# A graph network on one core: list compares on another engine, and the node work of a chunk over twelve message steps

**Profiler page.** How to read it: one execution, slowest core, us unless ns; L and a number is a source line. 1 busy time by engine, 2 the same in 40 slices (tenths; PEclk the granted TensorE clock), 3 DMA queues, 4 the chain that set the end, 5 groups by cost and what they waited for, 6 DMA issues and landing times.

```text
span 1993.7 us, 41167 instructions
## 1 busy us (share of the span) xinstructions
PE 1712.2 (86%) x11743; PEld 1347.6 (68%) x11743; DVE 1417.8 (71%) x4292; ACT 948.1 (48%) x1924; POOL 1447.6 (73%) x1440
## 2 busy tenths in 40 slices
PE   4599999898998998889889699899966898999766
PEld 4487777777777777777677476566666666666666
DVE  5667777777677677777767776688956776788544
ACT  1365555555555556555566554444422444444211
POOL 6777777777777777667667477777777577777773
PEclk8799999999999999899999899999988899999977
DMA  6254444444444455555555333333354333334354
GB/s 173 87 146 132 126 133 127 128 126 127 131 128 125 130 161 177 153 150 172 169 162 178 115 102 102 97 97 105 105 143 139 92 96 104 96 96 130 99 173 128
DMA packets 187821, 257.20 MB, mean 129 GB/s; under 512 B 33981, under 2 KB 110738, under 8 KB 187674
## 3 DMA queue, kind: packets, MB, share of 16 engines
q1 hardware_dynamic: 143130, 164.14, 27.6%
q0 software_dynamic: 44544, 91.32, 17.4%
HBM read 222.57 MB, written 32.76 MB: 128 GB/s over the span
## 4 chain that ended last, share of the span: by engine, by line
PE 32%; POOL 19%; issue 17%; DMA 13%; DVE 11%; ACT 4%; DVEq 2%; SPq 0%; POOLq 0%; ACTq 0%
POOL rows L657 18%; DMA rows<-table,idx 11%; PE bank L1271 8%; PE bank L1067 7%; PE bank L1256 3%; PE bank L1100 2%; PE bank L1107 2%; PE bank L1113 2%; PE bank L1022 1%; ACT tw L736 1%; DVE onehot L1433 1%; DVE msg L1576 1%; DVEq L1444 1%; DVE efT L1583 1%; DMA kept_onehots<-onehot 1%
## 5 line engine op out<-in xcount | busy, mean ns | idle before, releaser
L657 POOL DMA_INDIRECT rows<-table,idx x1392 | 1400.9, 1006 | 506.2 <-issue 382.3
L898 ACT CAST abuf<-bank 128x444 bf16<-128x444 f32 (+3 forms) x588 | 268.8, 544 | 280.5 <-PE bank L1256 280.5
L729 ACT ACTIVATE msg<-msg 128x512 f32<-128x512 f32 x196 | 123.9, 632 | 425.5 <-DVE msg L1576 425.2
L1271 PE MATMUL bank<-abuf,x 128*128 128x444 bf16 (+3 forms) x1176 | 321.1, 355 | 0.0
L1500 DVE TENSOR_SCALAR OD<-iota_w,perm_dst 128x112 f16<-128x112 f16 (+14 forms) x1470 | 278.5, 283 | 0.0
L1113 PEld LDWEIGHTS bank<-wn,efT 128*128 128x128 f32 x1568 | 208.2, 193 | 96.3 <-issue 95.8
L1576 DVE TENSOR_TENSOR msg<-bank,rows 128x512 f32<-128x512 f32 x196 | 134.7, 687 | 176.9 <-DMA rows<-table,idx 90.2
L736 ACT ACTIVATE tw<-tsb,cols 128x512 f32<-128x512 f32 x196 | 258.0, 1316 | 0.1
L1494 DVE TENSOR_TENSOR OS<-iota,perm_lo 128x1024 f16<-128x1024 f16 x216 | 189.2, 917 | 71.3 <-PE bank L1256 71.3
L1107 PE MATMUL bank<-h,we 128*128 128x512 f32 x392 | 208.3, 614 | 29.4 <-DVE efT L1583 29.2
L1452 DVE TENSOR_TENSOR sums<-sums,bank 128x256 f32 (+1 forms) x348 | 123.4, 355 | 134.1 <-PE bank L1067 110.2
(11 more groups left out here) (176 smaller groups left out, 2566.3 us busy)
## 6 DMA issues: line engine op xcount, KB each, us to landing
tsb<-in_edge_weight SPq DMA_DIRECT2D x196, 256.0 KB
ea<-in_edge_attr SPq DMA_DIRECT2D x196, 128.0 KB
rows<-table,idx POOLq DMA_INDIRECT x1392
onehot<-kept_onehots SPq DMA_DIRECT2D x76, 256.0 KB
dst_abs<-kept_onehots SPq DMA_DIRECT2D x76, 256.0 KB
kept_onehots<-onehot SPq DMA_DIRECT2D x38, 256.0 KB
kept_onehots<-dst_abs SPq DMA_DIRECT2D x38, 256.0 KB
table<-done_rows SPq DMA_DIRECT2D x19, 448.0 KB, 3.5
```

Source lines behind the costliest of these rows:

```text
L657: nc.gpsimd.indirect_dma_start(rows[:, u, j, :], None, table[ph][:, :], bass.IndirectOffsetOnAxis(ap=idx[:, u, j:j + 1], axis=0)).then_inc ...
L898: last = nc.scalar.copy(abuf[:, n % 2, k, 0:WIDTH[p]], tile_banks[k][:, 0:WIDTH[p]])
L1271: last = nc.tensor.matmul(B[6 + p % 2][:, 0:WIDTH[p]], x3[:, t, part, :] if part < 2 else x3l[:, t, :], abuf[:, n % 2, k, 0:WIDTH[p]], sta ...
```

**Timings so far.**

| what | value |
|---|---|
| median of 3 runs | 1981.81 us (1975.09 to 1985.03) |
| the profiled execution | 1995.49 us, span 1993.7 us |
| PE busy | 1712.2 us (86%) |
| POOL busy | 1447.6 us (73%) |
| DVE busy | 1417.8 us (71%) |
| ACT busy | 948.1 us (48%) |
| granted TensorE clock, mean | 0.951 |

**Computes.**

```python
# first layer, over the edges (the message phase)
ef  = relu(edge_attr @ We1 + be1) @ We2 + be2
ef  = ef * sigmoid(ts @ Wt + bt)
msg = relu(concat([x[src], ef], 1) @ Wn1 + bn1) @ Wn2 + bn2
x   = layernorm(x + (segment_sum(msg, dst) + x))
# then two more layers without edge attributes
h = x
for Wr, br, Wo in layers:                 # relu after the first alone
    agg = segment_sum(h[src], dst) / max(degree, 1)
    h   = agg @ Wr + br + h @ Wo
out = layernorm(x + h)
```

**Patch.** Four things move; no arithmetic changes. The 15 compares that make `MA` and `MC` go from GpSimd to VectorE, around the addition for chunk 5 of the table. The hooks run at all twelve steps of a superblock, and the pieces of a chunk's node work stand further apart (for the chunk of the last eight steps, the last four pieces fall into the steps after the last group). The mask work of VectorE is split into two parts, two steps apart. On SyncE's queue the store of a one-hot comes before the loads of the step, not after them, and the store of the finished rows one step later.

```diff
 # message_steps
-                    if c is not None and h < 2 * U:
+                    if c is not None:
                         hook(c, h)
...
             for k in range(NG, NG + lags):
                 step(k, k % U, k, None)
+                if k < NG + SBL - 2 * U:
+                    hook(NCH - 2, 2 * U + k - NG)
                 last_steps(k)
 # SyncE, sorted_order (the last eight steps likewise)
-                        if h == 10 and c is not None:
+                        if h == SBL - 1 and c is not None:
                             store(0, c, 0)
-                        edges(FIRST_SB + SBL * b + h, h % U, FIRST_SB // U + BR * b + h // U)
                         if c is not None:
                             keep_onehot(FIRST_SB + SBL * b + (h - 2 * U), h % U)
+                        edges(FIRST_SB + SBL * b + h, h % U, FIRST_SB // U + BR * b + h // U)
...
-                    if g == NG - 2 * U + 3:
+                    if g == NG - 2 * U + 5:
                         store(0, NCH - 2, 0)
 # GpSimd
-            pool.wait_ge(s["pool_lists"], 2)
-            for v in range(CA):
-                nc.gpsimd.tensor_scalar(MA[:, :, v, :], l_a[:, 0:NB * BC].rearrange("p (h c) -> p h c", c=16), float(v), None, ALU.is_equal).then_inc(s["pool_lists"], 1)
-            for v in range(CC):
-                nc.gpsimd.tensor_scalar(MC[:, :, v, :], l_c[:, 0:NB * BC].rearrange("p (h c) -> p h c", c=16), float(v), None, ALU.is_equal).then_inc(s["pool_lists"], 1)
 # VectorE
+            dve.wait_ge(s["pool_lists"], 2)
+            for v in range(CA):
+                nc.vector.tensor_scalar(MA[:, :, v, :], l_a[:, 0:NB * BC].rearrange("p (h c) -> p h c", c=16), float(v), None, ALU.is_equal).then_inc(s["list_masks"], 1)
             project(0, 5, 1, 2)
+            for v in range(CC):
+                nc.vector.tensor_scalar(MC[:, :, v, :], l_c[:, 0:NB * BC].rearrange("p (h c) -> p h c", c=16), float(v), None, ALU.is_equal).then_inc(s["list_masks"], 1)
 # ScalarE, message_hook
                     nc.scalar.copy(fm[:, 0, :], acc_a[:, bass.ds(c * CN, CN)])
+                if h == 1:
                     nc.scalar.copy(fm[:, 1, :], degree[:, bass.ds(c * CN, CN)]).then_inc(node[0]["lhs"], 1)
-                if h == 4:
+                if h == 6:
                     deviations(0, c, 0)
-                if h == 5:
+                if h == 7:
                     norm(0, c, 0, 0, False)
-                if h == 6:
+                if h == 8:
                     parts(0, c, 0, "hi")
-                if h == 7:
+                if h == 10:
                     parts(0, c, 0, "mid")
 # TensorE, message_hook
-                if h == 1:
-                    chunk_products(c, 0)
+                if h == 2:
+                    chunk_products(c, 0, (0,))
+                if h == 3:
+                    chunk_products(c, 0, (1,))
 # VectorE, build_late
-                if h == 3:
+                if h == 1:
                     masks(b + 1, 1)
-                if h == 8:
+                if h == 3:
+                    values(b + 1, 1)
+                if h == 7:
                     masks(b + 2, 0)
+                if h == 9:
+                    values(b + 2, 0)
 # VectorE, message_hook
-                if h == 2:
-                    messages_and_x(c, 0, pair(3))
-                if h == 3:
+                if h == 4:
+                    messages_and_x(c, 0, pair(3), BOTH, 2 * c + 1)
+                if h == 5:
                     row_stats(0, c, 0)
-                if h == 4:
+                if h == 6:
                     moments(0, c, 0)
-                if h == 5:
+                if h == 7:
                     norm_scale(0, c, 0, False)
-                if h == 6:
+                if h == 9:
                     parts(0, c, 0, "rest")
-                if h == 7:
+                if h == 11:
                     parts(0, c, 0, "low")
```

More of the change, by code:

```diff
@@ L252, in gnn_program @@
             "link", "passed_SP", "passed_Pool", "passed_PE", "passed_DVE", "passed_Activation", "acc_a_clear", "own_part", "inverse",
-            "build_consts", "pool_lists", "list_bits", "dst_copied", "counted", "cells_done", "summed", "over2_done", "over2_turned",
+            "build_consts", "pool_lists", "list_masks", "list_bits", "dst_copied", "counted", "cells_done", "summed", "over2_done", "over2_turned",
             "oh_mask", "masks_done", "ranked", "run_done", "slots_done", "unit_done", "perm_out", "tile_masks", "tiles_done", "tiles_out",
@@ L266, in gnn_program @@
         node = [{n: sem(f"node{m}_{n}") for n in (
-            "lhs", "product", "added", "stats", "mv", "std", "rstd", "shift", "rows", "rows_v")} for m in range(NPH)]
+            ("lhs", "product", "added", "rows") if m == 1 else
+            ("lhs", "product", "added", "stats", "mv", "std", "rstd", "shift", "rows", "rows_v"))} for m in range(NPH)]
         x_in = [sem(f"x_in{c}") for c in range(NCH)]
@@ L540, in sorted_order @@
                     g = NG - 2 * U + h
+                    keep_onehot(g - 2 * U, g % U)
                     edges(g, g % U, g // U)
-                    keep_onehot(g - 2 * U, g % U)
                 for g in range(NG - 2 * U, NG):
                     keep_onehot(g, g % U)
-                    if g == NG - 2 * U + 3:
+                    if g == NG - 2 * U + 5:
                         store(0, NCH - 2, 0)
@@ L987, in _ @@
             last.then_inc(s["bounds"], 1)
-            pe.wait_ge(s["pool_lists"], 2 + CA + CC)
+            pe.wait_ge(s["list_masks"], CA + CC)
             pe.wait_ge(s["dst_copied"], 1)
@@ L1417, in _ @@
                     last = nc.vector.tensor_tensor(to[:, :, j], frm[:, :, j], B[7][:, h * P:(h + 1) * P], ALU.subtract)
-            dve.wait_ge(s["pool_lists"], 4 + CA + CC)
+            dve.wait_ge(s["pool_lists"], 4)
             hi4, pre4 = (a[:, :].rearrange("p (g j) -> p g j", j=TPG) for a in (l_hi, l_pre))
@@ L1452, in fast_add, with spread_out @@
                 nc.vector.tensor_tensor(o, o, new, ALU.add).then_inc(s["acc_done"], 1)
+            def spread_out(a, b, half):
+                return a[:, bass.ds(b * BC + half * 16, 16)].unsqueeze(1).to_broadcast((P, NT, 16))
             def masks(b, half):
                 wait(dve, s["unit_done"], (b - 1) * GPB + 4 * half + 4)
[L1458 to L1462, removed]
+                nc.vector.tensor_tensor(OH[:, half, :, :], iota_b[:, :, :], spread_out(l_hi, b, half), ALU.is_equal).then_inc(s["oh_mask"], 1)
                 dve.wait_ge(s["oh_mask"], b * 2 + half + 1)
@@ L1465, in masks, with values @@
                     nc.vector.tensor_reduce(OHs[:, half, :, :], OH[:, half, :, :].rearrange("p t (i j) -> p i t j", j=TPG), AX.X, ALU.add)
-                nc.vector.tensor_tensor(SV[:, half, 0, :, :], OH[:, half, :, :], spread_out(l_lo), ALU.mult)
-                nc.vector.tensor_tensor(SV[:, half, 1, :, :], OH[:, half, :, :], spread_out(l_dst), ALU.mult).then_inc(s["masks_done"], 1)
+            def values(b, half):
+                nc.vector.tensor_tensor(SV[:, half, 0, :, :], OH[:, half, :, :], spread_out(l_lo, b, half), ALU.mult)
+                nc.vector.tensor_tensor(SV[:, half, 1, :, :], OH[:, half, :, :], spread_out(l_dst, b, half), ALU.mult).then_inc(s["masks_done"], 1)
             def rank_unit(b, i):
@@ L1523, in build_late @@
                         masks(h // (FIRST_SB - 1), int(h == 3))
+                        values(h // (FIRST_SB - 1), int(h == 3))
                     return
@@ L1526, in build_late @@
                     return
+                if h == 1:
+                    masks(b + 1, 1)
                 if h == 3:
-                    masks(b + 1, 1)
-                if h == 8:
+                    values(b + 1, 1)
+                if h == 7:
                     masks(b + 2, 0)
+                if h == 9:
+                    values(b + 2, 0)
             def all_windows(ph, g):
@@ L1715, in message_hook @@
             def message_hook(c, h):
-                if h == 2:
-                    messages_and_x(c, 0, pair(3))
-                if h == 3:
+                if h == 4:
+                    messages_and_x(c, 0, pair(3), BOTH, 2 * c + 1)
+                if h == 5:
                     row_stats(0, c, 0)
-                if h == 4:
+                if h == 6:
                     moments(0, c, 0)
-                if h == 5:
+                if h == 7:
                     norm_scale(0, c, 0, False)
-                if h == 6:
+                if h == 9:
                     parts(0, c, 0, "rest")
-                if h == 7:
+                if h == 11:
                     parts(0, c, 0, "low")
             def last_messages(t):
-                messages_and_x(NCH - 1, 1, pair(3), (t,), NCH - 1 + t)
+                messages_and_x(NCH - 1, 1, pair(3), (t,), 2 * (NCH - 1) + t)
                 row_stats(0, NCH - 1 + t, 1, (t,))
```

**Outcome.** Faster: a run takes 2.8% less time than it did.

| | before | after |
|---|---|---|
| median | 1980.7 us (1975.09 to 1985.03, 4 runs) | 1926.11 us (1923.97 to 1927.07, 4 runs) |
| ratio to before, 95% interval | | 0.9724 (0.9698 to 0.9751) |
| profiled execution | 1995.49 us | 1923.97 us |

The account below looks back on a forecast made before the run. The prediction took GpSimd's gathers to pace the message phase, with waiting as the loss beside node work. Sum: 1981.8 - 8 (prologue) - 24 (node work) + 2 (drain) = about 1952 us, range 1930 to 1971.

Parts of the forecast that it names:

- What bounds the kernel: Message phase: GpSimd's gathers set the pace; with node work 0.74 us a step are lost to waiting, no engine being full.
- Half of the 50 us back: Message steps with node work: of about 50 us lost to waiting over 68 steps, 24 us come back.
- About 8 us: Prologue: compares moved to VectorE at 0.35 to 0.5 us each let gathers start some 8 us earlier, and this stays.
- 2 us lost: Drain: 2 us lost where the last pieces of chunk 5 share it with the last chunk.
- The strongest way to the other side: Prologue compares take GpSimd's 1.4 us on VectorE and spread steps win nothing: about 1990 us; chance of slower 0.03.
- The later layers keep their time: Layers after the message phase studied here: no change in time, so no term in the sum.

**Why the prediction named the right mechanism and too small a gain.**

The forecast was 30 us (8 in the prologue, 24 in the steps with node work, less 2 in the drain), and 54.6 us came. The main cause is that the message steps with node work returned to the pace of GpSimd's gathers: 60 of them (groups 132 to 192) took 346.9 us before and 307.6 us after, by the traces. The second cause is the prologue: the first group came 14.8 us earlier.

- **What bounds the kernel: right.** It was said that gathers pace the message phase and that the loss with node work is waiting. One more memset on GpSimd for each group, which adds some 0.17 us to a turn of four gathers, lengthened a step by 0.26 us without node work and 0.18 us with it. Four gathers issued 1.25 us apart are 5.0 us of a step of 5.1 us, so GpSimd has almost no reserve to make up what it loses by waiting. It lost 42.4 us in these 60 steps before, and 4.9 us after.
- **"Half of the 50 us back": the term that was mis-sized most.** It was said that 0.74 us a step, or 50 us over the 68 steps with node work, were lost to waiting, and that half would come back, put at 24 us. Nearly all came back: 43.9 us from group 120 on, 39.3 us of them in the 60 steps. The reasons given for half were that TensorE stays nine tenths busy and that the turn of the loop still costs. TensorE then ran 94% busy at the gathers' pace; a busy share under 100% was no limit. The turn of the loop (the branch back at the end of a superblock) still stops VectorE for up to 3.5 us, 13.8 us in the 60 steps, but GpSimd no longer waits because of it. The reading that fits is that the four buffers of gathered rows cover one such stop, and did not cover it together with the other waits of a superblock of twelve steps; waits then do not add up as costs, and removing enough of them removes the whole loss. No run changed the number of buffers, so this part is argued and not shown.
- **Which waits.** With the node work put back in eight steps the 60 steps took 24.5 us more, with the stores of one-hots put back behind the loads 8.6 us more (a difference that the whole kernel's time, 1932.7 us, does not show clear of noise), with the masks in one piece 0.7 us less. With only the four pieces that split the rows into bf16 parts kept a step apart, and the rest of the node work crowded as before, 17.9 of the 24.5 us came back and the kernel took 1926.3 us. So it was these four pieces, handed between ScalarE and VectorE within one step, more than the crowding of the others. VectorE's waits for them, 18.9 us with the node work in eight steps, were gone. That the step between engines did it, and not that four pieces stand over four steps instead of two, is the likelier reading and was not tested apart. In the timeline of the kernel before, VectorE stands still for 3.17 us, because ScalarE makes the part after its sigmoid of the same step:

```profile
967.45 1.30 ACT L736 ACTIVATE tw<-tsb,cols 128x512 f32<-128x512 f32 x1
968.64 0.93 ACT L774 CAST x<-done_rows 128x896 f32 x1
...
969.72 1.09 DVE L1636 TENSOR_TENSOR nm<-done_rows,x 128x896 f32<-128x896 f32 x1 [3.17 <-ACT x L774]
```

- **"About 8 us" for the prologue: too small, for two reasons.** The compares were priced at 0.35 to 0.5 us, after a compare of two tensors (784 elements, 0.57 us); they took 0.28 us each by their mean and 3.1 us in all, as neighbours overlap. The page "VectorE: DVE Perf Modes" of the Trainium skill (section "The perf-mode tier table") lists a `tensor_scalar` on bf16 in SBUF at 4x and a `tensor_tensor` at 2x only. The trace, whose compares are on f16, agrees in the direction: 0.58 ns an element for the compare with a scalar (0.28 us) and 0.73 ns for that of two tensors (0.57 us). The two durations do not give the factors. Second, the gain was read from the start of the gathers, put at 8 us; they started 11.9 us earlier, behind the stored table and no longer behind the compares. But four groups of gathers fill the buffers, and then GpSimd waits for the first group to be consumed: 5.56 us before, 3.33 us after. What sets the start is the flag that the prologue writes, which came 15.5 us earlier (70.24 to 54.75 us), with TensorE's first step behind it (71.53 to 56.04 us). About 1 us of this lies ahead of the compares and is no effect of theirs. With the compares alone on VectorE the kernel took 1962.4 us, a ratio of 0.9901 to the kernel before, and its first group came 14.3 us earlier.
- **"2 us lost" in the drain, where the last pieces of chunk 5 now stand: right,** 1.4 us in the trace of the kernel after (11.6 to 13.1 us from group 192 to 195); other kernels with pieces there lost 2 to 4 us.
- **The strongest way to the other side,** compares as slow on VectorE as on GpSimd, did not come: 0.28 us each on VectorE against 1.4 us on GpSimd.
- **"The later layers keep their time": nothing speaks against it.** From the last group's addition to the end it was 876.4 us in the profiled execution before and 868.7 us in that after, but 857.7 to 870.2 us in the six other kernels, whose later layers have the same code. The profiled executions differ by 71.5 us and the medians by 54.6 us, because the execution before lay 14.8 us above its median and that after 2.1 us below.

What stays open: the lead, by which a group came earlier than before, also grew by 6.9 us in the steps without node work (groups 24 to 120, 5.14 us a step before, 5.06 to 5.09 us in the kernel after and in the five variants without extra work on GpSimd). With the compares alone on VectorE it grew by 4.7 us there. The two kernels with the compares on VectorE and the masks in one piece took 5.09 us a step, those with the masks in two 5.06 to 5.07 us, so the masks could account for some 2 us of the 6.9; the rest may be this one execution of the kernel before. The granted clock rose in the steps with node work too, from a mean of 0.96 of full speed to 1.00. It is no main cause. With the compares alone moved, and so with the node work as it was, one superblock ran at a granted clock of 1.00 and still took 69.7 us; the next ran at 0.93 and took 72.2 us, and in the kernel after a superblock took 62.6 to 62.9 us. So the clock goes with some 2.5 us of the 7 to 10 us that a superblock lost:

```profile
741.51:811.23 69.72, 59.82 (x412) 48.88 (x412) 52.13 (x149) 41.24 (x72) 48.66 (x51) 1.00 0.58 167
811.23:883.39 72.16, 63.51 (x412) 51.79 (x412) 52.21 (x149) 41.45 (x72) 45.05 (x47) 0.93 0.53 159
```

(Columns: stretch in us, its length, busy us of PE, PEld, DVE, ACT and POOL with their counts, granted clock, DMA share, GB/s.)

**What to carry to other kernels.**

Find the engine whose issue rate sets the pace where nothing disturbs it, and read the disturbed stretch against that rate: the difference is what can be won, and here nearly all of it came back. Put a step between a piece of work on one in-order engine and the piece on another that needs it; here, doing so for four pieces gave 17.9 of the 24.5 us that spreading the whole node work gave. And price an operation by a row of the same kind (one tensor and a scalar, or two tensors), not only of the same type.

**What the runs showed of the hardware.**

The same 15 compares of 128x480 f16 took 1.41 to 1.49 us each on GpSimd and 0.28 us each on VectorE, five times less, although the output lies in pieces of 16 elements. Moving the store of a one-hot ahead of one step's loads in SyncE's queue was enough to remove VectorE's waits for it: 17.6 us in 60 steps before, none in the kernel after nor with the node work put back in eight steps, and 8.7 us with the stores behind the loads again. One gather of 128 rows occupied GpSimd for 0.95 us, and the next began 0.30 us later.
